# Turning the first norm's rows of chunk 0 by DMA transposes, with the front's work placed anew

**Profiler page.** The page is one execution under the profiler, slowest core; times in us unless marked ns, Lnnn a source line. Parts: engine busy times, 40 slices in busy tenths (PEclk is TensorE's granted clock), DMA queues, the critical chain, the costliest instruction groups (busy, mean ns, idle before and its releaser), DMA issues.

```text
span 1032.7 us, 16146 instructions; the slowest of 8 cores (1027.1 to 1032.7 us)
## 1 busy us (share of the span) xinstructions
PE 1006.0 (97%) x5331; PEld 486.1 (47%) x5331; DVE 439.7 (43%) x815; ACT 404.3 (39%) x654; POOL 141.4 (14%) x158
## 2 busy tenths in 40 slices
PE   5999999999999999999899999999999999999997
PEld 4655444454554444445344444444444444444443
DVE  2243747565647474844521334243232333222123
ACT  3577546555546564542511312233022313121111
POOL 3123601323123431013020100000000000000000
PEclk9999999999999999999999999999999999999999
DMA  9999655455594535389999683232022201210002
GB/s 172 156 147 206 120 122 123 123 94 130 106 202 95 133 88 138 93 148 183 187 182 175 102 147 113 82 82 62 1 82 62 72 11 41 82 42 1 1 31 71
DMA packets 124687, 108.55 MB, mean 105 GB/s; under 512 B 83776, under 2 KB 100288, under 8 KB 124608
## 3 DMA queue, kind: packets, MB, share of 16 engines
q1 hardware_dynamic: 102816, 69.04, 27.7%
q0 software_dynamic: 21648, 38.29, 23.8%
q10 hardware_dynamic: 144, 0.20, 0.1%
HBM read 95.46 MB, written 25.17 MB: 117 GB/s over the span
## 4 chain that ended last, share of the span: by engine, by line
PE 93%; DMA 2%; DVE 2%; issue 1%; ACT 1%; SPq 0%; POOL 0%; DVEq 0%; ACTq 0%; POOLq 0%
PE pb L751 32%; PE pb L764 16%; PE pb L668 10%; PE pb L675 5%; PE pb L701 4%; PE pb L631 4%; PE pb L526 3%; PE pb L682 3%; PE pb L541 3%; PE pb L658 3%; PE pb L464 2%; PE pb L626 1%; PE pb L616 1%; PE pb L696 1%; PE pb L568 1%; PE pb L469 1%
## 5 line engine op out<-in xcount | busy, mean ns | idle before, releaser
L751 PE MATMUL pb<-arena 128*128 128x512 bf16 x1536 | 332.2, 379 | 0.0
L751 PEld LDWEIGHTS pb<-arena 128*128 128x128 bf16 x1536 | 150.3, 98 | 181.0
L764 PE MATMUL pb<-arena 128*128 128x512 bf16 (+2 forms) x792 | 166.5, 373 | 0.0
L1227 DVE SCALAR_TENSOR_TENSOR arena<-pb,arena 128x512 bf16<-128x512 f32 x96 | 65.9, 691 | 222.3 <-PE pb L751 187.2
L913 ACT ACTIVATE arena<-pb 128x512 bf16<-128x512 f32 x96 | 56.5, 597 | 216.2 <-PE pb L751 216.1
L668 PE MATMUL pb<-arena 128*128 128x512 bf16 x512 | 121.3, 381 | 2.3 <-ACT arena L791 2.3
L764 PEld LDWEIGHTS pb<-arena 128*128 128x128 bf16 x792 | 76.6, 98 | 89.6
L1324 POOL TENSOR_TENSOR arena<-arena 128x512 f32<-128x512 f32 (+3 forms) x81 | 89.2, 1101 | 152.9 <-ACT arena L856 149.6
L947 DVE BATCH_NORM_STATS2 st<-arena 128x6 f32<-128x512 f32 x160 | 102.9, 685 | 10.3 <-DVE arena L1068 2.5
L856 ACT ACTIVATE arena<-pb 128x512 bf16<-128x512 f32 (+2 forms) x144 | 78.8, 559 | 32.1 <-PE pb L526 20.1
L668 PEld LDWEIGHTS pb<-arena 128*128 128x128 bf16 x512 | 49.9, 98 | 61.7 <-issue 4.4
(11 more groups left out here) (148 smaller groups left out, 915.3 us busy)
## 6 DMA issues: line engine op xcount, KB each, us to landing
arena<-x SPq DMA_DIRECT2D x7, 2048.0 KB, 10.2
arena<-wgu POOLq DMA_DIRECT2D x23, 512.0 KB, 16.1
x2d<-arena SPq DMA_DIRECT2D x32, 256.0 KB, 2.7
y<-arena SPq DMA_DIRECT2D x15, 512.0 KB, 2.9
arena<-xT POOLq DMA_DIRECT2D x6, 1024.0 KB, 26.1
arena<-wdT POOLq DMA_DIRECT2D x3, 2048.0 KB, 35.1
od<-arena SPq DMA_DIRECT2D x32, 128.0 KB, 2.4
arena<-od SPq DMA_DIRECT2D x16, 256.0 KB, 6.3
```

The source lines that it names most:

```text
L751: mm = t.matmul(bank[:], wsb[:, ch, :], x3T[q % 2][:, ch, :], start=(ch == 0), stop=(ch == 7))
L764: mm = t.matmul(pb[b][:, 0:hi - lo], hs[h][:, 128 * j:128 * (j + 1)], wd_blk[h // 8][:, h % 8, lo:hi], start=(h == 0), stop=(h == NH - 1))
L1227: v.scalar_tensor_tensor(hs[h], pb[2 * (h % 4) + 1][:], INV127, hs[h], OP.mult, OP.mult).then_inc(hs_sb, 1)
```

**Timings so far.**

| what | value |
|---|---|
| time, median of 3 runs | 1034.12 us |
| time of the profiled execution | 1034.32 us |
| its span, slowest core (core 5) | 1032.7 us |
| spans of all cores | 1027.1 to 1032.7 us |
| TensorE matmuls busy | 1006.0 us (97%) |
| VectorE / ScalarE / GpSimd busy | 439.7 / 404.3 / 141.4 us |
| mean granted TensorE clock of the cores | 0.997 to 1.000 |
| chain that ended last, share of TensorE | 93% |

**Computes.**

```python
x = _layernorm(x + attention(x, Wq, Wk, Wv, Wo))      # first norm: x1
gates = _gates(x[:, 0, :], Wr)                        # top 2 of 8 experts
mid = jnp.einsum('blh,erh->belr', x, A)               # needs x1 transposed
expert_out = jnp.einsum('belr,ehr->belh', mid, Bw)
x = _layernorm(x + jnp.einsum('be,belh->blh', gates, expert_out))   # x2
Q, K, V = x @ W_Q, x @ W_K, x @ W_V
A = jnp.einsum('btc,bsc->bts', Q, K) * _get_D(0.99, T)
out = jnp.swapaxes(A @ V, -2, -1).reshape(B, T, C)
x = _layernorm(x + out)
h = jax.nn.silu(x @ wg.T) * (x @ wu.T)
x = _layernorm(x + h @ wd.T)
```

**Change tried.** SyncE now issues the four DMA transposes for chunk 0 too, each after its 128 rows of `x1` are there. The eight `X1` groups, 32 matmuls of 128 columns and eight copies out of PSUM, are gone, and `mid_mm(0)` waits for the DMAs. The tables are filled anew: `R0` goes from 121 to 118, and attention steps, projections, the M groups and chunk 0's tail stand at other places. No other matmul is added or dropped. (`X1_P` and its values stay in the tables but are no longer read.)

```diff
--- before.py
+++ after.py
@@ -33,39 +33,39 @@
-R0 = 121
-BEGIN = (-1, 9, 21, 34, 54, 65, R0 + 22, R0 + 91)
-DONE = (4, 14, 33, 54, 57, R0 - 5, R0 + 84, R0 + 145)
-PROJ = (None, (3, 5, 9), (14, 17, 20), (27, 31, 33), (37, 44, 46), (60, 62, 65), (R0 - 2, R0 + 7, R0 + 22), (R0 + 84, R0 + 88, R0 + 88))
-FLUSH = {4: (DONE[4] + 3, DONE[4] + 7), 5: (DONE[5] + 4, DONE[5] + 4), 7: (DONE[7] + 0, DONE[7] + 1)}
+R0 = 118
+BEGIN = (-1, 8, 20, 33, 50, 63, R0 + 23, R0 + 86)
+DONE = (4, 14, 33, 49, 55, R0 - 5, R0 + 75, R0 + 145)
+PROJ = (None, (4, 6, 6), (13, 14, 18), (25, 30, 30), (35, 42, 43), (59, 59, 60), (R0 - 3, R0 + 7, R0 + 22), (R0 + 84, R0 + 85, R0 + 86))
+FLUSH = {4: (DONE[4] + 2, DONE[4] + 4), 5: (DONE[5] + 0, DONE[5] + 0), 7: (DONE[7] + 0, DONE[7] + 2)}
 NSUM = 5
-RS = (None, None, None, None, None, DONE[5] + 17, DONE[6] + 7, DONE[7] + 7)
+RS = (None, None, None, None, None, DONE[5] + 18, DONE[6] + 2, DONE[7] + 4)
 NP = R0 + 8 * NG
 WO = (-43, -41, -39, -37, -37, -35, -34, -33)
-LN1 = -32
+LN1 = -31
 MID = -21
-BS = (-20, -20, -18, -17, -12, -12, -11, -10)
+BS = (-20, -19, -17, -17, -12, -12, -11, -10)
 LN2 = (-15, -9)
-LN3 = (-26, -26, -23, -16)
+LN3 = (-27, -26, -22, -18)
 LN3_0 = tuple(NP + i for i in LN3)
 LN3_H = ((14, 22), (4, 14), (7, 19))
-WO_0 = (27, 29, 32, 37, 39, 41, 49, 55)
-LN1_0 = (32, 58)
-GATES = (40, 46, 53, 56, 61)
-GATHER = 63
-AS_0 = 68
-MID_0 = 77
-BS_0 = (83, 85, 87, 91, 97, 98, 100, 100)
-LN2_0 = (93, 102)
-M_AT = (60, 68, 69, 76, 89, 93, 97, 100, 102, 104, 106, 111, 113, 116, 118, 119)
-X1_P = (73, 66, 62, 75, 70, 72, 63, 66)
-X2_P = (107, 114, 112, 108, 111, 119, 113, 117)
-SH_W = (0, 0, 0, 0, 0, 0, 0, 0)
-SH_B = (0, 0, 0, 0, 0, 0, 0, 0)
-EV_V = (1, 0, 0, 0, 0, 1, 0, 0, 0, 1, 1, 0, 0, 1, 1, 1, 0, 0, 1, 1, 0, 0, 0, 1)
-OT_V = (1, 1, 1, 1, 0, 0, 1, 1)
-XE_V = (0, 0, 1, 1, 1, 1, 0, 0, 1, 0, 0, 0, 1, 0, 0, 1)
-ME_V = (0, 1, 1, 1, 1, 1, 1, 0, 1, 1, 0, 0, 0, 0, 1, 1)
+WO_0 = (24, 26, 29, 32, 36, 38, 46, 52)
+LN1_0 = (28, 55)
+GATES = (39, 44, 51, 52, 60)
+GATHER = 56
+AS_0 = 66
+MID_0 = 79
+BS_0 = (83, 85, 86, 91, 96, 99, 101, 101)
+LN2_0 = (94, 102)
+M_AT = (57, 61, 67, 76, 86, 95, 97, 100, 102, 104, 106, 111, 112, 114, 115, 116)
+X1_P = (67, 69, 57, 64, 65, 70, 58, 63)
+X2_P = (107, 115, 112, 108, 111, 115, 113, 117)
+SH_W = (-6, -1, 0, 0, 0, 0, 0, 0)
+SH_B = (-2, 0, 0, 0, 0, 0, 0, 1)
+EV_V = (0, 1, 1, 1, 1, 1, 0, 0, 0, 0, 0, 1, 1, 1, 1, 0, 1, 0, 1, 1, 0, 0, 0, 1)
+OT_V = (1, 1, 0, 1, 1, 1, 1, 1)
+XE_V = (0, 1, 1, 1, 1, 1, 0, 1, 0, 0, 0, 0, 0, 1, 0, 1)
+ME_V = (1, 0, 1, 0, 1, 1, 0, 0, 1, 0, 0, 0, 0, 1, 1, 1)
 SPLIT = (1,)
 
 
@@ -208,7 +208,6 @@
 def r_groups(p):
 
     keys = []
-    keys += [("X1", m) for m in range(8) if p == X1_P[m]]
     if p in M_AT:
         keys.append(("M", M_AT.index(p)))
     n, g = divmod(p - R0, NG)
@@ -608,9 +607,7 @@
             def mid_mm(w):
                 if w == 0:
                     m_ring.wait_emptied(t, ("as", 0), ("as", 1))
-                    r_ring.wait_emptied(t, *[("X1", m) for m in range(8)])
-                else:
-                    t.wait_ge(x1T_ld, 64 * w)
+                t.wait_ge(x1T_ld, 64 * (w + 1))
                 m_ring.wait_free(t, ("mid", w))
                 for ch in range(NCH):
                     mm = t.matmul(m_ring.bank(("mid", w))[:], asel[:, ch, :], x1T[:, ch, :],
@@ -644,13 +641,7 @@
                 bank = r_ring.bank(key)
                 kind, n = key[0], key[1]
                 new_bank(key)
-                if kind == "X1":
-                    t.wait_ge(x1_sb, 4)
-                    for j in range(4):
-                        mm = t.matmul(bank[:, 128 * j:128 * (j + 1)],
-                                      x1[j][:, 128 * n:128 * (n + 1)],
-                                      ident[:], start=True, stop=True)
-                elif kind == "M":
+                if kind == "M":
                     m, h = n // 8 * 4 + n % 4, n // 4 % 2
                     t.wait_ge(ld_wqT[n // 8], 16)
                     t.wait_ge(ld_wkT[h], 16)
@@ -778,9 +769,6 @@
 
             def group(key):
                 kind, n = key[0], key[1]
-                if kind == "X1" and not XE_V[n]:
-                    r_ring.wait_filled(s, key)
-                    r_ring.empties(s.activation(x1T[:, n, :], r_ring.bank(key)[:], AF.Copy), key)
                 if kind == "M" and not ME_V[n]:
                     m, h = n // 8 * 4 + n % 4, n // 4 % 2
                     r_ring.wait_filled(s, key)
@@ -949,10 +937,7 @@
             def group(key):
                 kind, n = key[0], key[1]
                 bank = r_ring.bank(key)
-                if kind == "X1" and XE_V[n]:
-                    r_ring.wait_filled(v, key)
-                    r_ring.empties(v.tensor_copy(x1T[:, n, :], bank[:]), key)
-                elif kind == "M" and ME_V[n]:
+                if kind == "M" and ME_V[n]:
                     m, h = n // 8 * 4 + n % 4, n // 4 % 2
                     r_ring.wait_filled(v, key)
                     r_ring.empties(v.tensor_copy(M_s[:, m, 512 * h:512 * (h + 1)], bank[:]), key)
@@ -1325,7 +1310,7 @@
             for h in range(5, 21):
                 if h == 5:
                     m_ring.wait_filled(g, ("wo", 7, 3, 1))
-                    g.wait_ge(x1T_ld, 448)
+                    g.wait_ge(x1T_ld, 512)
                 if h == 12:
                     g.wait_ge(x1_sb, 32)
                 if h == 11:
@@ -1402,9 +1387,7 @@
                 if k < NW:
                     for j in range(4):
                         s.wait_ge(x1_sb, 4 * k + j + 1)
-                        if k == 0:
-                            continue
-                        if j == 0:
+                        if k and j == 0:
                             m_ring.wait_filled(s, ("mid", k - 1))
                         s.dma_start_transpose(out=x1T[:, :, 128 * j:128 * (j + 1)],
                                               in_=x1[j]).then_inc(x1T_ld, 16)
```

**Predicted.** The prediction took TensorE's stream to bound the kernel where the change acts. From 1034.1 us it subtracted 1.8 us for removed matmuls and 1 us for the new order, giving 1031.3 us, range 1027 to 1035.5 us.

**Outcome.** Run time went up by 2.0%.

The changed kernel takes 1052.2 us (median of 6 runs, 1050.71 to 1064.59) against 1033.51 us for the kernel before (6 runs). The ratio is 1.0199, with a 95% interval of 1.0174 to 1.0225: slower by 2.0%, with the whole interval above 1, and outside the predicted range of 1027 to 1035.5 us. The run of 1064.59 us had the cores of one die at a lower granted clock (0.967), which hardly moves a median. TensorE has 5299 matmuls where it had 5331, the 32 that the change removes, and yet the span grows.

What follows compares the result with a forecast made beforehand.

Steps and rivals of the forecast that it cites:

- TensorE's stream bounds the kernel: Between 12 and 200 us, only removing matmuls or the 7.2 us of TensorE idle time can move the end.
- 32 transposing matmuls less free 1.8 us: Chunk 0's eight groups of four transposing matmuls, at 0.056 us each, free about 1.8 us of TensorE, up to 2.4.
- a transpose lands in 3.3 us: Chunk 0's four added DMA transposes, 13 us one after the other, end near the need at 97.7 us.
- no new wait arises: At the matmul reading chunk 0's transposed rows no new wait is expected, though full DMA queues may slow transposes.
- the places give more room: Chunk 0's norm moves three places earlier and the reader two later, giving the DMA transposes more room.
- the new order saves 1 us: The front's new order can save or add idle time within 7.2 us; 1 us saved is likeliest.
- The strongest way to the other side: Transposes stuck behind weight loads, or denser front attention awaiting ScalarE, add 5 to 6 us: 1037 us; slower by over 0.5%: 0.09.

**Why the prediction was wrong.**

**The main cause.** The four DMA transposes of chunk 0 were put on the path of TensorE at a time when the DMA engines were full of cast loads. They shared those engines packet for packet (1796 packets of the cast queue to 1789 of the transposes' queue from 94 to 107 us), so that the last one landed at 113.4 us, while TensorE came to the matmul that reads them at 100.1 us. It waited 13.5 us and then ran about 5.7 us at half clock. With two weight loads and a load of x issued behind the transposes no core waited, and the ratio to the kernel before fell from 1.0199 to 1.0044: 1.55% of 1034 us, some 16 of the 20 us. With the transposes alone and every place as before, the ratio was 1.0133. The newly placed work cost a further 5 us or so (ratio 1.0050 with the rows turned on TensorE).

**That TensorE's stream bounds the kernel: right.** Its matmuls fill 96% of the span after, too, and what it waited in the front was lost at the end: retention began 15.4 us later, and none of this was won back behind it.

**That 32 transposing matmuls less free 1.8 us: not told apart.** With the new tables, turning by TensorE gave 1.0050 (1.0035 to 1.0064) and turning by DMAs, with two weight loads and the load of x behind them, 1.0044 (1.0030 to 1.0057). The gain is 0.6 us at the middle of the two, but the intervals overlap and only the second has loads moved, so these runs neither show the forecast size nor rule it out.

**That a transpose lands in 3.3 us, four in 13 us as an upper estimate, and that no new wait arises: wrong, and this step decided.** The 3.3 us was a median over a stretch in which every transpose was issued at 111 us or later, and from there to 145 us the cast queue moved 49 packets in all. Beside a full cast queue, landing took 19.4 us for the last transpose and 20.1 us for the slowest, and the issue itself up to 7.6 us where it takes 1.3. With three weight loads issued only behind the transposes, the last three landed in 3.4 us (median), so they are not slow by themselves. The forecast saw that the DMA engines were full from 50 to 100 us and named the transposes' delay as a danger, but its sum had no term for it. Counted in packets it has one: a transpose is 1056 small packets, and three of them at 138 packets per us take 23 us, where they went at 454 packets per us with hardly a load beside them. (The forecast counted four transposes behind the norm. The first block had been normalised at about 50 us, so it was three; that slip made its estimate too long, and did not save it.)

**That the places give more room: right, but by 0.8 us only.** The norm went from place 58 to 55, yet chunk 0's rows were all normalised at 86.7 us where it had been 85.1 us. The reader went from place 77 to 79 and from 97.7 to 100.1 us. The room went from 12.6 to 13.4 us. The weight loads were issued at 77.6 to 79.4 us where they had been at 70.9 to 72.7 us, but that decided little: with the transposes in the old places and the loads at 71.0 to 72.8 us, the cores waited 10.7 to 15.0 us, against 12.2 to 15.1 us.

**That the new order saves 1 us: wrong, it costs about 5 us.** The new tables with the turning on TensorE, free of the wait for the norm, had the ratio 1.0050. Retention then begins 2.5 us later than before (138.4 against 135.9 us, means), although it stands three groups sooner in the list, and takes 2.7 us longer to the MLP (393.1 against 390.4 us). Every run with the new tables has this second part (392.0 to 394.5 us, means), and the two with the old ones have not (390.4 and 389.5 us). Part of it lies near 500 us, where retention groups wait for VectorE and ScalarE to empty PSUM banks (2.60 and 1.42 us on the slowest core of the kernel with two weight loads and the load of x held, followed by eight matmuls in 3.42 us in place of 1.89). Such slowed matmuls stand there on six cores with the new tables and the turning on TensorE, on two before, and on none with the transposes in the old places. No single row shows the first part. Which of the moved numbers is behind either part was not tested and stays open.

**The strongest way to the other side named the cause and priced it at a third.** Transposes stuck behind the loads, or a denser front in which attention waits for ScalarE's exponentials, were to add 5 to 6 us. The first happened. The second is not seen: on three cores with the new tables and the turning on TensorE, attention matmuls waited 3.0 to 3.8 us for ScalarE, and 3.4 to 4.4 us before. The term lacked the turn-taking, and it lacked the clock: after a wait of 13.5 us the granted clock was at 1.2 GHz, and eight matmuls of 512 columns took 3.57 us where they take 1.89. The Trainium skill (TensorE: Matmul & The Clock Gate, section "Wait — 56ns, not 53.3ns?") has a cold array start matmuls of 512 columns 426.7 ns apart and a warm one 215.7 ns apart. The trace agrees, with starts 0.42 to 0.43 us apart at 117 us and 0.21 to 0.22 us at 99 us.

**What to carry to other kernels.**

Work taken off a full engine and given to DMAs is only cheaper if the DMAs land in time, and their landing must be priced at the moment at which they will be issued: take the duration from rows with the same traffic beside them, or count packets. A transfer of many small packets suffers much: here each packet of 0.25 KB had one of 1 KB of the other queue beside it. Before moving such a transfer onto the critical path, move the bulk loads away from it, but not to where their own readers wait (that turned a 13.5 us wait into one of 9.8 us, and the ratio went from 1.0199 only to 1.0160). When a wait of several us is possible on TensorE, add the half-clock stretch behind it, which was about 5.7 us long here behind a wait of 13.5 us.

**What the runs showed of the hardware.**

- Two DMA queues with work moved the same number of packets, not of bytes: 1796 and 1789 packets in 13 us, while the bytes were 1.81 and 0.44 MB. With hardly a cast load beside it the transposes' queue moved 454 packets per us; beside the cast loads, 138.
- Busy DMA queues can hold the issuing engine: beside the cast loads SyncE's issue of one transpose took 7.56 us, and with three weight loads issued later the same three issues took 1.23 to 1.29 us each.
- After a wait of 4.5 us by TensorE the granted clock was 0.50 from 104 to 107 us: on the core that waited so long the eight mid matmuls took 3.48 us, and on a core without a wait 1.89 us.
- Cores that run the same program parted by 10 us (1029.0 and 1039.1 us) in one execution. Retention began 7.5 us later on the second, which had waited 4.5 us for a transpose and run on at half clock where the first had not waited; the other 2.6 us came within the retention.
